# Routed feed-forward layer after cross-attention: late weight pieces redistributed over slots, routing tables built in two parts, first rows turned tile by tile

## The diff under test

The units go from 3+10+4+1+1 = 19 to 2+10+1+1+2+1 = 17, and the other 27 half pieces (before: 25) are split in slots 0 to 5 at a new list of steps; before, it was slot 0 and three steps in each of slots 1 to 6. `park_in` is queued behind the first two turns of slot 7's rows instead of ahead of all four. The one-hot tables for token numbers are built and multiplied alone; those for the routing weights follow once the numbers are out. TensorE's registers with the slots' places are loaded ahead of the last tile's turn. For slot 0 each tile is turned in a bank of its own and copied by a copy of its own, tiles 0 and 2 by ScalarE, 1 and 3 by VectorE. ScalarE gets a one-column SiLU ahead of slot 0. The clearing of banks 0 to 2 moves to the kernel's start and covers only columns that nothing else writes.

```diff
-UNITS = (3, 10, 4, 1, 1)
+UNITS = (2, 10, 1, 1, 2, 1)
-FILL = [*range(1, FC), *(FC * s + c for s in range(1, E) for c in (1, 3, 6))]
-FILL_HI = [*range(1, FC), *(FC * s + c for s in range(1, E) for c in (0, 3, 5))]
+FILL = [FC * s + c for s, chunks in enumerate(((1, 2, 5, 6), (3,), (1, 3, 5, 6, 7), (1, 3, 5, 6, 7), (1, 2, 3, 5, 6, 7), (1, 2, 3, 5, 6, 7))) for c in chunks]
+FILL_HI = [k - 1 if k >= 2 * FC and k % FC == 1 else k for k in FILL]
...
             for s in range(NS - 1):
-                if s == E - 2:
-                    park_in()
                 for half in range(2):
+                    if s == E - 2 and half == 1:
+                        park_in()
                     for i in range(2):
                         turn_tile(s + 1, 2 * half + i)
...
-            def xgT_copy(s, half):
-                act.wait_ge(xgt_mm, SUB * s + 2 * half + 2)
...
+            def xgT_copy(i):
+                act.wait_ge(xgt_mm, i + 1)
+                nc.scalar.activation(xgT[0][:, :, i * P:(i + 1) * P], first_bank[i][:, 0:2 * P].bitcast(BF16).rearrange("p (c n) -> p c n", c=4),
+                                     ACT.Copy).then_inc(xgT_by_act, 1)
...
-                if j == NU - 2:
-                    xgT_copy(0, 0)
                 if j == NU - 1:
-                    xgT_copy(0, 1)
+                    xgT_copy(0)
                 difference(j)
                 if j + 2 < NU:
                     late_hi_part(j + 2)
+
+            xgT_copy(2)
+            nc.scalar.activation(sq_junk[:, 0:1], sq_junk[:, 1:2], ACT.Silu)
...
+            for n in range(3):
+                nc.vector.memset(bank[n][:, (462, 462, 308)[n]:512], 0.0).then_inc(bank_ready, 1)
             ln1_stats_of(0)
...
-                for k, v in enumerate((r_toks, halves(r_wh), halves(r_wl))):
-                    nc.vector.tensor_tensor(rtab[:, g, k], here[:, g], spread(v, NTP), ALU.mult).then_inc(route_t, 1)
+                nc.vector.tensor_tensor(rtab[:, g, 0], here[:, g], spread(r_toks, NTP), ALU.mult).then_inc(route_t, 1)
 
             dve.wait_ge(route_mm, 2)
-            step(nc.vector.tensor_copy(r_tab.rearrange("p k n -> p (k n)"), bank[2][:, 0:3 * NTP]))
...
-            nc.vector.tensor_tensor(slot_w[:, :], r_tab[:, 1, :], r_tab[:, 2, :], ALU.add)
+            for q in range(RG):
+                g = slice(q * G, (q + 1) * G)
+                for k, v in ((1, halves(r_wh)), (2, halves(r_wl))):
+                    nc.vector.tensor_tensor(rtab[:, g, k], here[:, g], spread(v, NTP), ALU.mult).then_inc(route_w, 1)
...
-            for n in range(3):
-                nc.vector.memset(bank[n][:, :], 0.0).then_inc(bank_ready, 1)
-
+            dve.wait_ge(route_mm, 3)
+            step(nc.vector.tensor_copy(r_tab.rearrange("p k n -> p (k n)"), bank[1][:, 0:2 * NTP]))
+            nc.vector.tensor_tensor(slot_w[:, :], r_tab[:, 0, :], r_tab[:, 1, :], ALU.add).then_inc(w_ready, 1)
+
+            for i in (1, 3):
+                dve.wait_ge(xgt_mm, i + 1)
+                nc.vector.tensor_copy(xgT[0][:, :, i * P:(i + 1) * P],
+                                      first_bank[i][:, 0:2 * P].bitcast(BF16).rearrange("p (c n) -> p c n", c=4)).then_inc(xgT_by_dve, 1)
...
+            differences(UNITS[1])
+            for j in range(2 * TT):
+                if j == TT:
+                    differences(UNITS[2])
+                if j % (2 * TT // RG) == 0:
+                    pe.wait_ge(route_t, 2 * (j // (2 * TT // RG) + 1))
+                g, o = j // JL, j % JL
+                ins = nc.tensor.matmul(bank[2][:, 0:NTP], oneh[:, g, :, o], rtab[:, g, 0, :, o], start=(j == 0), stop=(j == 2 * TT - 1))
+            ins.then_inc(route_mm, 1)
+            differences(UNITS[3])
             for j in range(2 * TT):
                 if j % (2 * TT // RG) == 0:
-                    if j == 0:
-                        differences(UNITS[1])
-                    pe.wait_ge(route_t, 4 * (j // (2 * TT // RG) + 1))
+                    pe.wait_ge(route_w, 2 * (j // (2 * TT // RG) + 1))
                 g, o = j // JL, j % JL
-                ins = nc.tensor.matmul(bank[2][:, 0:3 * NTP], oneh[:, g, :, o], rtab[:, g, :, :, o].rearrange("p k n -> p (k n)"),
+                ins = nc.tensor.matmul(bank[1][:, 0:2 * NTP], oneh[:, g, :, o], rtab[:, g, 1:3, :, o].rearrange("p k n -> p (k n)"),
                                        start=(j == 0), stop=(j == 2 * TT - 1))
             ins.then_inc(route_mm, 1)
...
-            differences(UNITS[2])
-            pe.wait_ge(idx_ready, 1)
-            turned_rows(0, 0)
-            differences(UNITS[3])
-            turned_rows(0, 1)
             differences(UNITS[4])
+            turned_rows(0)
+            turned_rows(1)
+            differences(UNITS[5])
+            turned_rows(2)
             pe.wait_ge(slots_ready, 1)
             at, length = slot_table()
             set_length(0)
-            pe.wait_ge(bank_ready, 3)
+            turned_rows(3)
+            pe.wait_ge(w_ready, 1)
```

More of the change, by code:

```diff
@@ L172, in moe_attention_kernel @@
         r_w = sm(2 * TT)
-        r_wh, r_wl = sm(2 * TT, F16), sm(2 * TT, F16)
+        r_wh, r_wl = rt(2 * TT, F16), rt(2 * TT, F16)
         r_sl = sm(2 * TT)
@@ L178, in moe_attention_kernel @@
         r_sizei = rt(E, I32)
-        r_tab = rt(3 * NTP).rearrange("p (k n) -> p k n", k=3)
+        r_tab = rt(2 * NTP).rearrange("p (k n) -> p k n", k=2)
         r_free = rt(NTP)
@@ L203, in moe_attention_kernel @@
         A5, A6, A7 = bank[5], bank[6], bank[7]
-        up_bank, in_bank, turn_bank = [bank[0:2], bank[2:4]], bank[6], bank[7]
+        up_bank, turn_bank = [bank[0:2], bank[2:4]], bank[7]
+        first_bank = bank[6], bank[7], bank[5], bank[0]
         def y_bank(s, kc):
@@ L284, in moe_attention_kernel @@
         route_t = sem("route_t")
+        route_w = sem("route_w")
         route_mm = sem("route_mm")
         idx_ready = sem("idx_ready")
+        w_ready = sem("w_ready")
+        bank_ready = sem("bank_ready")
         slots_ready = sem("slots_ready")
-        bank_ready = sem("bank_ready")
         rconst_ready = sem("rconst_ready")
         xgt_mm = sem("xgt_mm")
-        xgT_ready = sem("xgT_ready")
+        xgT_by_act = sem("xgT_by_act")
+        xgT_by_dve = sem("xgT_by_dve")
         xg_turned = [sem(f"xg_turned{p}") for p in range(2)]
@@ L853, in _ @@
                         yT_copy(s - 1, c - 1)
-                    if k in FILL_HI[0:len(LATE) - NU]:
+                    if k in FILL_HI:
                         late_hi_part(NU + FILL_HI.index(k))
@@ L1086, in _ @@
                 nc.vector.tensor_tensor(oneh[:, g], r_cols.unsqueeze(1).broadcast_to([P, G, P, JL]), spread(r_pos, P), ALU.is_equal).then_inc(route_t, 1)
-                for k, v in enumerate((r_toks, halves(r_wh), halves(r_wl))):
-                    nc.vector.tensor_tensor(rtab[:, g, k], here[:, g], spread(v, NTP), ALU.mult).then_inc(route_t, 1)
+                nc.vector.tensor_tensor(rtab[:, g, 0], here[:, g], spread(r_toks, NTP), ALU.mult).then_inc(route_t, 1)
             dve.wait_ge(route_mm, 2)
-            step(nc.vector.tensor_copy(r_tab.rearrange("p k n -> p (k n)"), bank[2][:, 0:3 * NTP]))
-            step(nc.vector.scalar_tensor_tensor(out=r_free, in0=r_tab[:, 0, :], scalar=0.0, in1=r_pad, op0=ALU.is_equal, op1=ALU.mult))
-            nc.vector.scalar_tensor_tensor(out=slot_tok[:, :], in0=r_tab[:, 0, :], scalar=-1.0, in1=r_free, op0=ALU.add, op1=ALU.add).then_inc(idx_ready, 1)
-            nc.vector.tensor_tensor(slot_w[:, :], r_tab[:, 1, :], r_tab[:, 2, :], ALU.add)
+            toks = bank[2][:, 0:NTP]
+            step(nc.vector.scalar_tensor_tensor(out=r_free, in0=toks, scalar=0.0, in1=r_pad, op0=ALU.is_equal, op1=ALU.mult))
+            nc.vector.scalar_tensor_tensor(out=slot_tok[:, :], in0=toks, scalar=-1.0, in1=r_free, op0=ALU.add, op1=ALU.add).then_inc(idx_ready, 1)
+            for q in range(RG):
+                g = slice(q * G, (q + 1) * G)
+                for k, v in ((1, halves(r_wh)), (2, halves(r_wl))):
+                    nc.vector.tensor_tensor(rtab[:, g, k], here[:, g], spread(v, NTP), ALU.mult).then_inc(route_w, 1)
             every = lambda v: v.unsqueeze(1).broadcast_to([P, NS, E])
@@ L1149, in _ @@
                         result(SUB * (s - 1) - 1)
-                    if k in FILL[0:len(LATE) - NU]:
+                    if k in FILL:
                         late_lo_part(NU + FILL.index(k))
@@ L1257, in _ @@
             transposed_x(0)
+            pe.wait_ge(bank_ready, 3)
             pe.wait_ge(kvw_in, 16 * KC)
@@ L1347, in _, with turned_rows @@
             long = [nc.tensor.shape_register(n) for n in range(2)]
[L1349 to L1362, removed]
+            def turned_rows(i):
+                pe.wait_ge((xg_in if i < 2 else xg_first)[i % 2], 16)
+                A = first_bank[i][:, 0:2 * P].bitcast(BF16)
+                for c in range(4):
+                    ins = nc.tensor.transpose(A[:, c * P:(c + 1) * P], gathered(i)[:, c * P:(c + 1) * P], ident[:, :])
```

(4 more changed lines are left out.)

## What the kernel has to compute

```python
def step(acc, inputs):                      # for each of 8 experts
    gup, dn, ce = inputs
    g, u = jnp.split(x @ gup.T, 2, axis=-1)
    acc = acc + ce[:, None] * (jax.nn.silu(g) * u @ dn.T)
    return (acc, None)

x = x + differential_cross_attention(_layernorm(x), ctx)     # 16 heads, x is 8 x 256 x 256, ctx 8 x 77 x 256
probs = softmax(_layernorm(x) @ gate_w.T)                    # 2048 tokens, 8 experts
w, idx = top_k(probs, 2);  w = w / sum(w)
x = x + scan(step over experts, hidden 1024)                 # each token to its two experts
```

## The kernel as it stood

| | before |
|---|---|
| median of 3 runs | 588.61 us (584.62 to 589.33) |
| the profiled execution, its own time | 581.16 us |
| its span in the trace | 579.2 us |
| TensorE busy in the span | 503.0 us (87%) |
| VectorE / ScalarE / GpSimd busy | 388.4 / 347.2 / 272.6 us |
| mean granted TensorE clock | 0.939 |
| slot 0's first matmul starts | 273.90 us |

### Profiler output for the unedited kernel

How to read it: one execution, slowest core, us unless ns; L and a number is a source line. 1 busy time by engine, 2 the same in 40 slices (tenths; PEclk the granted TensorE clock), 3 DMA queues, 4 the chain that set the end, 5 groups by cost and what they waited for, 6 DMA issues and landing times.

```text
span 579.2 us, 12061 instructions
## 1 busy us (share of the span) xinstructions
PE 503.0 (87%) x3715; PEld 367.5 (63%) x3730; DVE 388.4 (67%) x801; ACT 347.2 (60%) x643; POOL 272.6 (47%) x347
## 2 busy tenths in 40 slices
PE   5577889999997887987899999991999999999970
PEld 3454556767674555433768888881888888777640
DVE  5345567998876764793788887782577677665551
ACT  2210778988887982565877776671565566645530
POOL 5105555657545551004136775523576555654244
PEclk9995899999999996699899999997899999999995
DMA  7657666876767334543867775625464455564124
GB/s 217 200 166 205 206 174 181 260 211 184 237 211 189 123 101 128 173 163 100 193 143 149 156 138 131 126 38 137 92 101 83 84 87 98 97 71 72 19 27 45
DMA packets 88089, 79.87 MB, mean 138 GB/s; under 512 B 49176, under 2 KB 73368, under 8 KB 87896
## 3 DMA queue, kind: packets, MB, share of 16 engines
q1 hardware_dynamic: 76512, 63.38, 39.6%
q0 software_dynamic: 11520, 15.74, 16.9%
HBM read 49.08 MB, written 22.41 MB: 123 GB/s over the span
## 4 chain that ended last, share of the span: by engine, by line
PE 64%; DMA 10%; DVE 9%; ACT 7%; issue 5%; SPq 3%; POOL 2%; ACTq 0%; POOLq 0%; DVEq 0%
PE bank L1396 26%; PE bank L1413 13%; PE bank L1231 4%; PE bank L1217 3%; PE bank L1185 3%; DMA FB<-w 2%; PE bank L1240 2%; PE bank L1425 2%; PE bank L1254 2%; DMA WE<-WE 2%; DVE FB L1117 2%; DVE FB L1121 2%; PE bank L1266 2%; PE bank L1199 2%; ACT FB L837 2%
## 5 line engine op out<-in xcount | busy, mean ns | idle before, releaser
L1396 PE MATMUL bank<-FB,WE 128*128 128x0 bf16 x1440 | 189.7, 282 | 16.0 <-DMA FB<-FB 12.4
L1396 PEld LDWEIGHTS bank<-FB,WE 128*128 x1440 | 138.1, 99 | 46.4 <-issue 15.6
L671 POOL DMA_INDIRECT out<-FB,slot_tok x60 | 99.1, 1652 | 85.7 <-DVE FB L1133 81.8
L1121 DVE TENSOR_TENSOR FB<-FB 128x512 bf16<-128x512 f32 x120 | 83.4, 695 | 46.1 <-ACT FB L837 43.8
L837 ACT ACTIVATE FB<-FB 128x512 bf16<-128x512 f32 x120 | 75.6, 630 | 63.8 <-DVE FB L1117 63.1
L662 POOL DMA_INDIRECT FB<-x_parts,slot_tok x60 | 61.8, 1030 | 94.9 <-DMA FB<-FB 51.9
L1413 PE MATMUL bank<-FB,WE 128*128 128x0 bf16 x720 | 104.3, 281 | 2.3 <-DVE FB L1121 1.8
L1117 DVE TENSOR_TENSOR FB<-FB,bank 128x512 f32<-128x512 f32 x120 | 82.3, 686 | 34.6 <-ACT FB L831 31.9
L831 ACT ACTIVATE FB<-bank 128x512 f32<-128x512 f32 x120 | 71.3, 594 | 44.9 <-PE bank L1396 42.3
L1413 PEld LDWEIGHTS bank<-FB,WE 128*128 x720 | 68.9, 98 | 20.3 <-issue 4.6
L595 POOL TENSOR_TENSOR WE<-FB,WE 128x256 bf16<-128x256 f32 x104 | 67.6, 678 | 23.7 <-ACT WE L702 23.7
(11 more groups left out here) (176 smaller groups left out, 624.8 us busy)
## 6 DMA issues: line engine op xcount, KB each, us to landing
FB<-w SPq DMA_DIRECT2D x26, 512.0 KB, 5.4
WE<-w SPq DMA_DIRECT2D x44, 256.0 KB, 3.4
WE<-q_parts SPq DMA_DIRECT2D x32, 200.0 KB
WE<-x SPq DMA_DIRECT2D x16, 256.0 KB, 5.2
q_parts<-FB SPq DMA_DIRECT2D x32, 128.0 KB
x_parts<-WE SPq DMA_DIRECT2D x20, 128.0 KB, 3.8
out<-WE SPq DMA_DIRECT2D x20, 128.0 KB, 5.3
q_parts<-WE SPq DMA_DIRECT2D x16, 128.0 KB
```

The costliest lines, as they stand in the source:

```text
L671: pool.indirect_dma_start(out=out, out_offset=bass.IndirectOffsetOnAxis(ap=slot_tok[:, c:c + 1].bitcast(U32), axis=0), in_=y_sb[c % 2], in ...
L1121: nc.vector.tensor_tensor(hT[k % 3][:, 1, :], hid[k % 2], hT[k % 3][:, 0, :], ALU.subtract).then_inc(lo_ready, 1)
L1396: ins = nc.tensor.matmul(to, wf[:, bass.ds(at + o, P)], xgT[s % 2][:, 2 * part + kc, :].shape_from_register(long[s % 2]), start=(z == 0), ...
```

## On the chip

Change in run time: -3.3%.

| | before | after |
|---|---|---|
| median | 587.55 us (584.62 to 589.33, 4 runs) | 566.86 us (564.63 to 572.59, 4 runs) |
| ratio | | 0.9667 (95% interval 0.9581 to 0.9754) |
| profiled execution, span | 581.16 us, 579.2 | 564.63 us, 562.8 |
| granted TensorE clock, mean | 0.939 | 0.946 |
| first matmul of slot 0 | 273.90 us | 270.40 us |

A forecast was written before the change was run, and what follows sets the result against it. The prediction took the routed layer to be bounded by TensorE, its slots following with hardly a gap except ahead of slot 7. It summed 588.6 - 13.8 - 2 + 2 = 574.8, say 575 us, between 568 and 583.

The forecast's parts named there:

- The wait was put at 13.8 us: Ahead of slot 7: TensorE's 12.4 us wait for a DMA and the half-clock step behind it (1.4 us) should go.
- Slot 0 starts within 1 us of before: Ahead of slot 0: shorter token tables gain little, as TensorE becomes late with 64 table matmuls (+4.5 us); -2 us counted.
- The place loads: Ahead of slot 0: loading the slot places (1.64 us) still takes TensorE's own time.
- ScalarE's table load: Ahead of slot 0: the load of 1.28 us leaves the path, within the part counted at -2 us.
- The crowding of slots 2 to 5: Slots 2 to 5: five or six half pieces split instead of three, 0.69 us of VectorE each; +2 us counted.
- The rival in which loads and turns come late in those slots: Slots 2 to 5: denser loads delay pieces or turns, 5 us each; nothing gained at slot 0; 597 us; chance of slower 0.03.

## Afterwards

### Why the prediction was right in direction and too small in size

- **Main cause of the outcome.** The kernel before stood still ahead of slot 7, because the copy of expert 7's parked weights could start only after the last late half piece was split, at step 54, in slot 6. The turns of slot 7's rows stood behind it in SyncE's in-order queue, and the gathers of that slot's later tiles waited for the first turns. Ending the splits at step 47 lets the copy start at 378.95 us instead of 392.63, and TensorE goes from slot 6 to 7 with no wait for a transfer. The new list of steps and the new order in the queue, without the edits of the routing and of slot 0's turns, took 570.47 us beside 586.76: 16.3 of the 20.7 us. With the new list alone the wait is gone, too (572.42 us beside 584.63); with the order alone 7.4 us of it are left (579.0 us). With the old end of the splits and the old order put back into the changed kernel, the wait was 12.4 us again (581.82 us). The prediction named this cause. One line of its chain it misread: it took the 5.44 us from 393.05 on for the copy, but that line (`FB<-FB`) is the first turn behind it. The copy, queued at 392.63, landed 5.3 us later and the turn ran beside it; over four traces the turn beside the copy took 5.24 to 6.10 us, and the later turns in three of these chains 2.84 to 2.99. The sum doesn't change by this.

- **The wait was put at 13.8 us, which is low for a typical execution.** The prediction took the idle time of one trace (12.4 us) and one slow group of matmuls behind it (1.4 us). In that trace this was right: the distance from slot 6 to 7 (third step to third step) went from 30.98 to 17.58 us. In a second profile of the same kernel TensorE waited 13.1 us, ran three groups at the low clock behind the wait (2.78, 1.31 and 2.33 us), and the distance was 33.09 us. With only the routing edits, it waited 12.4 us, ran three such groups (2.78, 1.31 and 2.22 us), and the distance was 32.32 us. Against 16.9 to 17.6 us without the wait, the three traces so give 13.4 to 16.2 us. The timed 16.3 us by themselves don't exclude 13.8, as their interval is 11.6 to 19.5 us. The profiled execution that the prediction used, at 581.16 us, lay below all 19 timed executions of one comparison (582.57 to 591.5 us) and above one of 13 in another (579.88).

  With the wait filled by useless matmuls the granted clock stayed at 1.00 and the distance was 29.86 us. So the wait itself, 12.4 to 13.1 us, is most of the cost, and the lower level of TensorE's clock behind it adds 1.5 to 3.1 us. (The timed runs with the filled wait don't resolve this, 583.62 us beside 584.63.) The Trainium skill, TensorE: Matmul & The Clock Gate, section "Part 1: The HAM clock gate", says that an idle array falls back to 1.2 GHz and returns to 2.4 GHz once it works; the groups of twelve at 2.78 us behind the wait against 1.33 later, and at 1.50 with the wait filled, agree. The prediction set this term on a timed median of 588.6 us, so it mixed a fast trace with a typical time.

- **"Slot 0 starts within 1 us of before" was wrong; this is the step that failed most clearly.** The prediction held that TensorE would become what is late, with 64 table matmuls at 0.14 us each instead of 32 (+4.5 us), so that VectorE's shorter tables would bring nothing. In the traces slot 0 starts 17.5 to 17.6 us behind the first one-hot table instead of 21.4 to 22.7, and the kernel with only the routing edits, 581.82 us beside 586.76, measured -4.9 us (interval 2.3 to 7.7) where the prediction counted -2. TensorE did become what is late: in the kernel after it waited for none of slot 0's gathers, where before it waited 1.4 us for two. But the price was wrong. A table matmul of 180 columns takes 0.19 us (1.49 for eight), one of 60 columns 0.08 (0.66 for eight), one of 120 columns 0.116 (3.71 for 32). The 64 new ones together take 6.3 us and the 32 old ones 6.0: 0.4 us more and not 4.5. And of these, the 3.71 us of the weight matmuls moved behind the row numbers, where the rows are being gathered: they end at 263.98 us, and the last of slot 0's four gathers is only issued at 264.75. The row numbers, which GpSimd needs for its gathers, are out 6.54 us behind the first table instead of 10.30. Of the 3.8 us, 2.5 are the shorter tables, 0.8 the last eight matmuls, and 0.4 a copy of 180 columns that is gone.

  From the row numbers to the first matmul it is 11.0 us in the new versions and 11.1 to 12.4 in the old. With the tables in one pass again, all else as changed, the numbers are back at 10.30 and the kernel takes 570.88 us; there no weight matmul follows the numbers, yet the rest is 10.97 us against 11.04. In that version TensorE waited 2.1 us for gathers instead, and its granted clock was 0.76 from 266 to 278 us, where the kernel after has 1.00 from 260 to 270.4. So the weight matmuls filled a wait, and on balance they added 0.1 us. The place loads didn't leave TensorE's path, as the prediction had it: they still stand between the third and the fourth tile's turn (1.40 us of issue at 269.18), and only the smaller copies follow.

- **ScalarE's table load was said to leave the path with its 1.28 us.** It left it, and gave next to nothing. From slot 0's first matmul to its third step it is 7.86 us, and 7.96 before; over all traces it is 7.6 to 7.9 with the new routing and 7.9 to 8.0 with the old. The timeline of the kernel after shows what took its place:

```profile
268.87 1.28 ACT L828 ACT_TABLE_LOAD   x1
...
275.52 0.63 ACT L779 ACTIVATE WE<-WE 128x512 bf16<-128x512 f32 x1 [1.35 <-DMA WE<-w]
```

  The first late half piece of slot 0 may be loaded only after the last turned tile of slot 0, and stands in SyncE's queue behind two turns of slot 1's rows (269.40 and 270.77). It is queued at 272.13 and lands at 275.50 us. ScalarE, which takes its work in order, now waits 1.35 us for it, and the step's rest and `down` matmuls behind it. Before, where the table load stood in the slot's first step, ScalarE waited only 0.21 us for that piece. The Trainium skill, ScalarE: Activation LUTs, section "What ACT_TABLE_LOAD costs", has about 1283 ns for the load itself; the trace's 1.28 us agree.

- **The crowding of slots 2 to 5 was put at +2 us and is about zero.** Slots 0 to 6 took 102.36 us after and 101.68 before. Over the five traces with splits up to step 54 the same stretch goes from 101.6 to 102.8, and over the four with the new list from 101.7 to 103.3. VectorE had room enough for five or six pieces: TensorE waited for it 0.8 us in all between 285 and 385 us, as it did before, and not at all between 350 and 450 us. The rival in which loads and turns come late in those slots didn't happen.

- **The sum.** Forecast were -13.8, -2 and +2 us on a median of 588.6; measured were -16.3 and -4.9 for the two parts, -20.7 on a median of 587.55 for both, and nothing that stands clearly against it. The forecast of 575 us (568 to 583) was 8 us too high, 1 us of it from the median it started at, and the time 1.1 us below the range. All three errors had one sign: gains taken from the lowest trace, and costs taken at their upper end.

### What to carry to other kernels

When a queue works in order, look for the transfer in it that waits for an unrelated, late event: what it holds up is charged to everything behind it, and try moving the event earlier before reordering the queue: here the first took away the whole wait, the second 5 of 12.4 us. A product that only the end needs can be taken out of the chain that leads to the first gather, and put where the gathers run: here 3.71 us of matmuls behind the row numbers lengthened the way from there to the first matmul by 0.1 us. Before you take a term from a single trace, compare that trace's time with the median: here the profiled execution was 6 us faster than the median, and the distance over the very wait that was to be removed was 2.1 us shorter in it than in a second profile.

### What the runs showed of the hardware

- The price of one idle stretch of 12 to 13 us on TensorE varies behind it: once one group of twelve matmuls at 2.78 us, twice two groups of twelve (2.78 and 2.33, 2.78 and 2.22) and one of six (1.31), where 1.33 and 0.67 are usual. The granted clock from 395 to 425 us was 0.83, 0.72 and 0.77. With matmuls in the wait it was 1.00, and no group took over 1.50.
- A transposing transfer that ran beside a copy of 1024 KB took 5.24 to 6.10 us to land in four traces, and 2.84 to 2.99 without the copy in three of them.
- The matmuls with one-hot tables took 0.08 us each with 60 columns, 0.116 with 120 and 0.19 with 180, all at a granted clock of 1.00.
- Executions of one kernel with the same work differ already before slot 0: the first routing table comes at 252.48 to 258.07 us over the traces of this study, while the stretch from it to the row numbers is the same to 0.01 us in six of them.
